# One ring of four PSUM banks, six buffered P pairs and reordered jobs in a causal attention kernel

### What is the reference?

```python
# per core: x (1, 1024, 256); 16 heads of 64; biases b_in, b_out
xn = layernorm(x)
proj = xn @ W_in.T + b_in              # q, k, v: 16 heads x 64 each
q, k = rope(q, sin, cos), rope(k, sin, cos)
att = where(tril, q @ k.T * 64 ** -0.5, -inf)
y = softmax(att) @ v                   # per head, 1024 x 64
attn = concat_heads(y) @ W_out.T + b_out
x_prev = shift xn down by one row
r = sigmoid((mu_r * xn + (1 - mu_r) * x_prev) @ W_r)
kk = (mu_k * xn + (1 - mu_k) * x_prev) @ W_k
ffn = r * (relu(kk) ** 2 @ W_v)
out = x + attn + ffn
```

### Which lines change?

The banks of `m_ps` join `g_ps` in one ring of four, which every job but scores and P.V takes in turn, the maxima too. P gets six pairs of tiles, a pair holding both heads of a step, the first key block too; the cut and the add on GpSimd work on a pair, with the first add of a half writing `acc` from two pairs. The chunks of the maxima are reordered so that the second chunk of a row takes the first's maximum along, and the join of maxima is gone. The jobs stand at other steps of the unit: output projections 0 and 1 in the unit itself, row sums of the first half at step 6 of it, P.V last in each step, and the feed-forward blocks in the last two units. The rope products are taken for each projection by itself. In the beginning the first weights are loaded ahead of the other constants, the layer norm's statistics are split from the rest, and the bias matmul reads the bias by broadcast.

```diff
-P_BUFS = 4
+PAIRS = 6
+BANKS = 4
...
-CHUNKS = [(h, t, lo) for h in range(2) for t in range(NT) for lo in range(0, P * (t + 1), HALF)]
+FAR = NT // 2
+CHUNKS = [(h, t, lo) for h in range(2)
+          for t, lo in ([(t, 0) for t in range(FAR, NT)] + [(t, 0) for t in range(FAR)] + [(t, HALF) for t in range(FAR, NT)])]
+
+
+def on_diagonal(n):
+
+    half, j, h = TILES[n]
+    return P * j >= HALF * half
+
+
+def adds_through(step):
+
+    unit, s = divmod(step, STEPS)
+    if step < 0:
+        return 0
+    done = [sum(TILES[2 * i][1] > 0 for i in range(k + 1)) for k in range(STEPS)]
+    return unit * done[-1] + done[s + int(TILES[2 * s][1] == 0)]
...
-FFN_AT = ((0, "ffs"), (2, "ffx"), (4, "ffk"), (7, "ffr"), (9, "ffv"))
-
-FFN_BESIDE = {NP - 3: 2, NP - 2: 3}
-
-
-MAX_COUNT = (0, 0, 1, 1, 3, 3, 1, 4, 4, 4, 3, 0)
+FFN_AT = ((0, "ffs"), (1, "ffx"), (4, "ffk"), (7, "ffr"), (8, "ffv"))
+
+FFN_BESIDE = {NP - 2: 2, NP - 1: 3}
+
+
+MAX_COUNT = (0, 0, 1, 4, 2, 3, 4, 2, 2, 4, 2, 0)
...
+def values(u, first, count):
+
+    return [("pv", dict(n=n, u=u)) for n in range(2 * first, 2 * first + 2 * count)]
 
 
 def slot(u):
 
     has_prev, has_next, has_after_next, has_third = u > 0, u + 1 < NP, u + 2 < NP, u + 3 < NP
     pu, nu, nnu = u - 1, u + 1, u + 2
-    v_steps = [("vproj", dict(k=2 * (u % 2) + k, u=u - u % 2 + 2)) for k in range(2)] if u - u % 2 + 2 < NP else []
-    at_step = {s: [] for s in range(STEPS)}
-    at_step[0] += v_steps[1:]
-    if u % 2 and u + 3 < NP:
-        at_step[4].append(("wvload", dict(u=u + 3)))
-        at_step[8].append(("wv", dict(u=u + 3)))
+    work = {s: [] for s in range(STEPS)}
+    late = {s: [] for s in range(STEPS)}
+    v_jobs = [("vproj", dict(k=2 * (u % 2) + k, u=u - u % 2 + 2)) for k in range(2)] if u - u % 2 + 2 < NP else []
+    if has_after_next:
+        for half, (first, second) in enumerate(((0, 1), (7, 8))):
+            work[first].append(("proj", dict(half=half, part=0, u=nnu)))
+            work[second] += [("proj", dict(half=half, part=1, u=nnu)), ("radd", dict(half=half, u=nnu))]
+        work[6].append(("hi", dict(half=0, u=nnu)))
+        work[6].append(("lo", dict(half=0, u=nnu)))
+        work[10].append(("hi", dict(half=1, u=nnu)))
+        work[11].append(("lo", dict(half=1, u=nnu)))
+    if has_third:
+        work[0].append(("wload", dict(u=u + 3)))
+        work[9].append(("whi", dict(u=u + 3)))
+        work[10].append(("wlo", dict(u=u + 3)))
     if u in FFN_BESIDE:
         for s, kind in FFN_AT:
-            at_step[s].append((kind, dict(f=FFN_BESIDE[u])))
+            work[s].append((kind, dict(f=FFN_BESIDE[u])))
+    work[2] += v_jobs[:1]
+    work[11] += v_jobs[1:]
+    if u % 2 and u + 3 < NP:
+        work[8].append(("wvload", dict(u=u + 3)))
+        work[11].append(("wv", dict(u=u + 3)))
     if has_prev:
-        at_step[1] += [("sum", dict(half=1, u=pu)), ("norm", dict(half=1, u=pu))]
-        for k, s in enumerate((4, 5, 9, 10)):
-            at_step[s].append(("oproj", dict(k=k, u=pu)))
+        for s, k in ((5, 2), (6, 3)):
+            work[s].append(("oproj", dict(k=k, u=pu)))
+        late[2] += [("sum", dict(half=1, u=pu)), ("norm", dict(half=1, u=pu))]
+    for s, k in ((9, 0), (10, 1)):
+        work[s].append(("oproj", dict(k=k, u=u)))
     if not has_next:
-
-        at_step[7] += [("sum", dict(half=0, u=u)), ("norm", dict(half=0, u=u))]
-        at_step[10] += [("oproj", dict(k=k, u=u)) for k in range(2)] + [("store", dict(k=k)) for k in range(2)]
-    if has_after_next:
-        for half, (first, second, added) in enumerate(((2, 3, 4), (5, 6, 7))):
-            at_step[first] += [("proj", dict(half=half, part=0, u=nnu))]
-            at_step[second] += [("proj", dict(half=half, part=1, u=nnu)), ("rope", dict(half=half, u=nnu))]
-            at_step[added] += [("radd", dict(half=half, u=nnu))]
-        at_step[5].insert(0, ("hi", dict(half=0, u=nnu)))
-        at_step[6].insert(0, ("lo", dict(half=0, u=nnu)))
-        at_step[10].append(("hi", dict(half=1, u=nnu)))
-    if has_third:
-        at_step[0].append(("wload", dict(u=u + 3)))
-        at_step[7].append(("whi", dict(u=u + 3)))
+        work[11] += [("store", dict(k=k)) for k in range(2)]
+    if has_next:
+        work[11].append(("mt", dict(u=nu)))
+    if has_prev:
+        late[0] += values(pu, STEPS - 1, 1)
+    for s in range(1, STEPS):
+        late[s] += values(u, s - 1, 1)
+    late[6] += [("sum", dict(half=0, u=u)), ("norm", dict(half=0, u=u))]
     ev = []
     if has_next:
-        ev += [("operands", dict(u=nu))]
-    ev += v_steps[:1]
-    if has_prev:
-        ev += last_values(pu)
-        ev += [("sum", dict(half=0, u=pu)), ("norm", dict(half=0, u=pu))]
+        ev.append(("operands", dict(u=nu)))
     for s in range(STEPS):
-        qk = [("qk", dict(n=n, u=u)) for n in (2 * s, 2 * s + 1)]
-        pv = [("pv", dict(n=n, u=u)) for n in (2 * s - 2, 2 * s - 1)] if s else []
-
         count = MAX_COUNT[s] if has_next else 0
         maxima = [("max", dict(idx=sum(MAX_COUNT[:s]) + k, u=nu)) for k in range(count)]
-        places = (qk[:1], qk[1:], at_step[s], pv)
-        for place, work in enumerate(places):
-            ev += work
-            if place >= len(places) - count:
-                ev.append(maxima.pop(0))
-    if has_next:
-        ev.append(("mt", dict(u=nu)))
-    if has_third:
-        ev.append(("wlo", dict(u=u + 3)))
-    if has_after_next:
-        ev.append(("lo", dict(half=1, u=nnu)))
+        ev.append(("qk", dict(n=2 * s, u=u)))
+        ev += maxima[:1]
+        ev.append(("qk", dict(n=2 * s + 1, u=u)))
+        ev.append(("cut", dict(n=2 * s + 1, u=u)))
+        if s:
+            ev.append(("add", dict(n=2 * s - 1, u=u)))
+        elif has_prev:
+            ev.append(("add", dict(n=2 * STEPS - 1, u=pu)))
+        ev += maxima[1:2] + work[s] + maxima[2:] + late[s]
     return ev
...
+    ev = [("xload", dict(half=0)), ("wload", dict(u=0)), ("xload", dict(half=1)), ("turns", {}), ("wvload", dict(u=0)), ("weights", {})]
+    ev += [("stats", dict(half=0)), ("ln", dict(half=0))] + weights_of(0)[1:] + [("stats", dict(half=1))]
+    ev += [("xt", dict(half=0, c=c)) for c in range(CK)] + [("ln", dict(half=1))]
+    ev += proj(0, 0) + [half_("radd", 0, 0)] + [("xt", dict(half=1, c=c)) for c in range(CK)] + [("wv", dict(u=0))]
+    ev += [half_("hi", 0, 0), half_("lo", 0, 0)] + proj(1, 0) + [half_("radd", 1, 0)]
+    ev += weights_of(1) + [v(0), half_("hi", 1, 0), half_("lo", 1, 0), ("operands", dict(u=0)), ("spread", {}), ("ffs", dict(f=0)), ("ffx", dict(f=0))]
+    ev += [v(1), ("bo", {})] + proj(0, 1) + [half_("radd", 0, 1), ("ffk", dict(f=0)), ("ffr", dict(f=0)), v(2)]
+    ev += mx(0, 4) + [half_("hi", 0, 1), half_("lo", 0, 1), ("xb", {})] + mx(4, 6)
+    ev += proj(1, 1)[:1] + mx(6, 8) + proj(1, 1)[1:] + [half_("radd", 1, 1)] + mx(8, 12)
...
-            e.bank = before["g_ready"] % 2
-            e.bank_reader, e.bank_read = g_read[-2] if len(g_read) >= 2 else ("bo_ready", 0)
+            e.bank = before["g_ready"] % BANKS
+            e.bank_reader, e.bank_read = g_read[-BANKS] if len(g_read) >= BANKS else ("bo_ready", 0)
             reader = G_JOBS[kind]
-            g_read.append((reader, before[reader] + (2 * f["part"] + 2 if kind == "proj" else 1)))
+            g_read.append((reader, before[reader] + (2 if kind == "proj" else 1)))
         if kind == "qk":
-            half, j, h = TILES[e.n]
-            if j == 0:
-
-                e.acc_free = last_sum[half]
-            else:
-                e.p_slot = len(p_tiles) % P_BUFS
-                e.pv_free = p_tiles[-P_BUFS] if len(p_tiles) >= P_BUFS else 0
-                e.acc_taken = len(p_tiles) - P_BUFS + 1
-                p_tiles.append(before["qk_done"] + 1)
+            step = STEPS * e.u + e.n // 2
+            e.pv_free = 2 * (step - PAIRS) + 2
+            e.acc_taken = adds_through(step - PAIRS)
+        if kind == "add":
+            e.acc_free = last_sum[TILES[e.n][0]]
...
-                    ins = mm(g[:, 0:D], y_sb[:, P * p:P * p + P], wo_sb[:, p, :],
+                    ins = mm(g[:, 0:D], bv_sb[:, p:p + 1].broadcast_to([P, P]), wo_sb[:, p, :],
...
-                if (h, t, lo) == (0, 0, 0):
+                if e.idx == 0:
                     pe.wait_ge(operands_h0, e.before("operands_h0"))
-                elif (h, t, lo) == (1, 0, 0):
+                elif e.idx == len(CHUNKS) // 2:
                     pe.wait_ge(operands_h1, e.before("operands_h1"))
 
-                pe.wait_ge(max_done, at_least(e.counted["max_done"] - 1))
-                m = m_ps[e.idx % 2]
+                g = job(e)
                 width = max(min(P * (t + 1) - lo, HALF), 256)
-                mm(m[:, 0:width], q1[s][:, h, P * t:P * t + P], k1[s][:, h, lo:lo + width], start=True, stop=True)\
-                    .then_inc(max_scores, 1)
+                done(e, mm(g[:, 0:width], q1[s][:, h, P * t:P * t + P], k1[s][:, h, lo:lo + width], start=True, stop=True))
...
-                if j == 0:
```

(172 more changed lines are left out.)

17 lines of the change are left out of this document (3 added, 14 removed).

### What did one profiled run look like?

One profiled execution on the slowest core, in us unless ns is written; L12 is line 12 of the kernel. 1 busy time (PEld: TensorE's weight loads), 2 busy tenths in 40 slices (PEclk: granted clock), 3 DMA queues, 4 the chain that ended last, 5 costly groups with the idle time before them and its releaser, 6 DMA issues.

```text
span 437.8 us, 5983 instructions; the slowest of 8 cores (432.8 to 437.8 us)
## 1 busy us (share of the span) xinstructions
PE 372.4 (85%) x1672; PEld 229.8 (53%) x1672; DVE 241.1 (55%) x534; ACT 164.4 (38%) x317; POOL 258.9 (59%) x352
## 2 busy tenths in 40 slices
PE   1178468799879997899899979998999989989974
PEld 1167346575446644664566446644675636644442
DVE  5377277327744774277737762787477735551121
ACT  2323231333344333432353336323635353534411
POOL 4023910237785588357855785578567866675680
PEclk9999776899999999999999999999999999998996
DMA  7700930192018400840085008400840074000011
GB/s 210 211 24 20 238 80 0 33 212 70 1 32 192 115 1 14 194 108 0 7 192 140 2 0 195 119 1 12 188 94 0 0 179 111 1 2 1 0 49 48
DMA packets 17776, 33.89 MB, mean 77 GB/s; under 512 B 4176, under 2 KB 11344, under 8 KB 17744
## 3 DMA queue, kind: packets, MB, share of 16 engines
q1 hardware_dynamic: 17360, 32.47, 30.8%
q0 software_dynamic: 384, 1.05, 1.0%
HBM read 7.22 MB, written 1.05 MB: 19 GB/s over the span
## 4 chain that ended last, share of the span: by engine, by line
PE 48%; POOL 18%; issue 14%; DVE 6%; SPq 6%; ACT 4%; DMA 3%; POOLq 1%; ACTq 0%; DVEq 0%
POOL acc L893 13%; PE y_ps L523 9%; PE g_ps L452 6%; PE m_ps L483 6%; PE st_ps L507 6%; PE st_ps L508 5%; PE g_ps L542 4%; PE g_ps L531 4%; POOL p_sb L878 3%; PE g_ps L466 3%; SPq L937 3%; ACT p_sb L654 2%; POOL rope L869 2%; DMA w_raw<-wqk 1%; PE g_ps L559 1%
## 5 line engine op out<-in xcount | busy, mean ns | idle before, releaser
L893 POOL TENSOR_TENSOR acc<-acc,p_sb 128x512 f32<-128x512 f32 (+3 forms) x160 | 160.0, 1023 | 31.0 <-PE y_ps L523 24.4
L654 ACT ACTIVATE p_sb<-st_ps 128x512 f32<-128x512 f32 (+3 forms) x160 | 71.1, 469 | 152.1 <-POOL acc L893 79.2
L483 PE MATMUL m_ps<-k,q 128*128 128x512 f32 (+1 forms) x192 | 81.4, 439 | 17.1 <-DVE row_max L807 9.9
L803 DVE CUSTOM_DVE_ANT_0 masked<-m_ps,mask_b 128x128 bf16<-128x128 f32 (+3 forms) x128 | 61.3, 487 | 44.6 <-PE m_ps L483 44.6
L507 PE MATMUL st_ps<-q,k 128*128 128x512 f32 (+1 forms) x192 | 70.4, 371 | 9.1 <-ACT p_sb L654 4.4
L483 PEld LDWEIGHTS m_ps<-k,q 128*128 128x128 f32 x192 | 36.9, 193 | 73.9 <-issue 28.8
L523 PE MATMUL y_ps<-p_sb,v 128*64 128x512 f32 (+3 forms) x320 | 68.2, 488 | 7.8 <-ACT p_sb L654 5.0
L508 PE MATMUL st_ps<-q,k 65*128 65x512 f32 (+1 forms) x192 | 66.0, 349 | 0.0
L878 POOL TENSOR_SCALAR_AFFINE_SELECT p_sb<-p_sb 128x128 f32<-128x128 f32 x112 | 35.9, 326 | 43.4 <-ACT p_sb L654 42.7
L807 DVE TENSOR_REDUCE row_max<-m_ps 128x1 f32<-128x512 f32 x64 | 44.0, 688 | 24.1 <-PE m_ps L483 23.0
L507 PEld LDWEIGHTS st_ps<-q,k 128*128 128x128 f32 x192 | 36.2, 189 | 35.1 <-issue 15.8
(11 more groups left out here) (81 smaller groups left out, 482.0 us busy)
## 6 DMA issues: line engine op xcount, KB each, us to landing
q<-parts SPq DMA_DIRECT2D x92, 128.0 KB, 2.4
k<-parts SPq DMA_DIRECT2D x92, 128.0 KB, 2.4
w_raw<-wqk SPq DMA_DIRECT2D x8, 256.0 KB, 3.3
out_acc<-x SPq DMA_DIRECT2D x2, 512.0 KB, 5.1
wo_sb<-wo SPq DMA_DIRECT2D x1, 1024.0 KB, 11.2
wv_raw<-wv SPq DMA_DIRECT2D x4, 256.0 KB, 4.2
out<-out_acc SPq DMA_DIRECT2D x4, 256.0 KB, 2.2
cos_sb<-cos_t SPq DMA_DIRECT2D x1, 512.0 KB, 7.7
```

The costliest lines, as they stand in the source:

```text
L483: mm(m[:, 0:width], q1[s][:, h, P * t:P * t + P], k1[s][:, h, lo:lo + width], start=True, stop=True)\
L654: A(probs(e), st_ps[e.n % 2][:, c0:HALF], ACT.Exp, scale=SCALE).then_inc(exp_done, 1)
L803: ins = nc.vector.tensor_tensor_reduce(out=masked[:, e.idx % 2, 0:width], in0=m_ps[e.idx % 2][:, 0:width], in1=mask_b[:, HALF - width:HALF ...
L893: tt(a, a, probs(e), ALU.add).then_inc(acc_done, 1)
```

### What were the times without the change?

| | |
|---|---|
| time, median of 2 runs | 440.06 us (439.64 to 440.47) |
| profiled execution, its own time | 439.5 us |
| its span, slowest core (all: 432.8 to 437.8) | 437.8 us |
| PE busy | 372.4 us (85%) |
| PEld busy | 229.8 us (53%) |
| DVE busy | 241.1 us (55%) |
| ACT busy | 164.4 us (38%) |
| POOL busy | 258.9 us (59%) |
| mean granted clock of TensorE, by core | 0.958 to 0.969 |
| chain that ended last | PE 48%, POOL 18%, issue 14%, DVE 6%, SPq 6% |

### What happened to the run time?

Change in run time: +5.6%.

The changed kernel takes 465.29 us (median of 11 runs) against 440.2 us before (10 runs). Some executions of any of these kernels have cores at a lower granted clock and take longer, so the ratios here compare the others: 1.056, 95% interval 1.053 to 1.059. It is slower, and the forecast of 402 us had the wrong sign.

What follows compares the result with a forecast made beforehand. It took GpSimd's row sums to pace the first part of each middle unit and dense TensorE work the rest. 440 - 31 - 5 - 5 = 399 us, taken as 402 for unseen lags, range 385 to 424.

Steps and rivals of the forecast that it cites:

- The step that failed: In the middle units: the change leaves TensorE's work as it is, and GpSimd no longer sets the average pace.
- The size of the gain from more P tiles: In seven units: twelve P tiles in six pairs let adds lag by five steps; 4.5 us each, 31 us.
- The adds' own work: On GpSimd: 80 adds of double width cost 140 to 160 us, against 160.0 us in 160 instructions.
- The sum of 16 to 17 us: TensorE's work in a middle unit's GpSimd part: seven steps, one projection and a dozen short maxima, instead of 22 us.
- The last unit: It stays with GpSimd; merged cuts and a start of P.V sums that does not block exp give 5 us.
- The start: The first projection's weights, loaded first, leave the layer norm as the limit: 5 us.
- The ring of four banks: Removes part of the waits for maxima, a few us, but maxima queue behind jobs ScalarE reads; nothing counted.
- The strongest way to slower: Late paired cuts hold up P.V on the diagonal, 0.8 us in each of 64 steps: about 450 us; slower 0.04.

### Why was the prediction wrong?

**The main cause.** The kernel got 25 us slower because, at each change of unit, the row-sum matmul came to wait for an add that it doesn't need. The changed source waits for all adds that stand before it in the job list, and the reordering had put the first add of the next unit there. GpSimd comes to that add only after the cut that follows the exponentials of the new unit's third step, and in five of the seven places after 2.6 us of rope sums too. TensorE idled 23.0 us in seven such places, one at each change of unit. With that one wait made exact the kernel took 436.1 and 442.6 us instead of 465.3, level with the 440.2 us before, with the idle time gone and none in its place; the median span of four cores was 428 us, against 458 to 459 in the changed kernel and 434 before. What is lost beyond the 23 us fits the granted clock, which was 0.62 of 2.4 GHz in the 4 us behind one such stall and 1.00 before it; that this part is the clock's was read from the trace, not tried alone.

**The step that failed: that the change leaves TensorE's path as it was and only frees it.** The prediction priced work (fewer and wider adds, more P tiles) and took over the waits unchanged. It read the buffers and didn't ask of each moved job what it waits for at its new place. Two moved jobs, both at the change of unit, show what that missed. The row sums are the first. The second is the transpose of the maxima, which feeds the next unit's first scores through ScalarE and a DMA: it was set last in the unit, only a 0.65 us P.V covers the trip, and TensorE idled 14.6 us in seven places. Moving it ahead of the V projection cut this from 14.3 to 2.8 us in the kernel with the exact wait and brought that to 430.5 us, 0.9725 of the time before. But the move was worth only 3 to 8 us, as TensorE's waits for the DMAs that lay out the next operands grew from 4.2 to 14.1 us. The DMA of the maxima took 1.8 us from issue to landing, for 16 rows of 128 numbers. The Trainium skill, "DMA: Bandwidth & Descriptors", section "Anatomy of one DMA — SWDGE (gpsimd) path", has a fixed part of about 2.0 us; its case is GpSimd's path and this one SyncE's, and the measured 1.8 us is near it.

**The size of the gain from more P tiles: too large, as these waits did not set the pace.** It was put at 31 us over the seven units from the first to the last transpose of maxima, on the ground that for half of each unit the chain of waits ran through GpSimd and that TensorE had 16 to 17 us of work in 22 us. The adds' own work was forecast at 140 to 160 us and came to 136.8. With ten P tiles in the old kernel and the adds left as they were, 79 us of ScalarE's waits went away, but the seven units gained only 8.8 us. In the old kernel the profile has TensorE busy 286.6 of the 306.5 us of these units, so with its work unchanged its idle time left 19.9 us to gain there, not 31. TensorE's own timeline would have said so: in the stretch where the chain ran through GpSimd, from 196 to 217.7 us, it stood idle for 0.82, 0.52 and 0.82 us, and nearly all the rest was matmuls end to end. The sum of 16 to 17 us was too low; it counted seven steps, one projection and the maxima, and left out two output projections (about 0.9 us each) and the V projection (1.4 us) that the timeline shows in the same stretch. A chain that runs through an engine says that this engine ended last there, not that the others had slack to give.

**The last unit.** The forecast was 5 us less. More P tiles alone gave 4.2 us in the old kernel. In the changed one the last unit took 8.3 us more (56.8 against 48.5), with a feed-forward block moved into it, a stall of 3.33 us before the row sum, and a granted clock of 0.77 against 0.86. With the wait of the row sums made exact it took 52.1 us, so 4.7 of the 8.3 us were that wait's. How the rest divides was not tried.

**The start.** The forecast was 5 us from loading the first weights ahead; the first transpose of maxima came at 77.1 instead of 82.8 us, 5.7 us earlier. The kernel with the exact wait, and the one with the earlier transpose of the maxima as well, have the same beginning and came there at 80.3 and 79.1 us, the old kernel with ten P tiles at 85.6 instead of 82.8. So the size held within a scatter of about 3 us; it was not tried alone.

**The ring of four banks.** The prediction counted nothing for it, as its two effects might cancel. They don't: with maxima back in two banks of their own, and with the exact wait and the earlier transpose in both, the kernel took 436.4 us instead of 430.5 (0.989 and 0.9725 of the time before), with 21.3 us of TensorE's idle time before maxima that VectorE had not taken, against 5.0.

**The strongest way to slower was another one.** It named paired cuts that hold up P.V, at about 450 us. In the changed kernel TensorE waited 1.6 us in all for a cut before P.V. Slower was right to fear, the mechanism wasn't there, and a chance of 0.04 for slower was far too small for a change that moves nearly every job in an in-order list.

**Open.** The granted clock is 0.94 to 0.95 in the profiled run of the kernel with the exact wait and the earlier transpose, against 0.96 to 0.97 before, with 14.1 us of waits for the operands' DMAs in it. Whether starting these DMAs earlier gives that back was not tried.

### What carries over to other kernels?

When a change reorders jobs in an in-order stream, go through every moved job and ask what count it waits for at the new place and what stands before that count on the engine that raises it; a wait of the form "all that came before me in the list" changes its meaning with the order. For each result that travels through other engines and a DMA to the next stage, add up the trip and see that as much independent work stands between. And before pricing a wait that a chain of waits shows, read the idle time of the bounding engine in the same stretch: here 79 us of ScalarE's waits were worth 12 us.

### What did the runs show of the hardware?

VectorE's subtraction of 128x1024 elements from two SBUF operands took 1.71 us on average before and 2.24 us after, with the same shape and count, and between 1.21 and 2.88 us singly in the changed kernel. GpSimd's cut of 128x256 took 0.41 us as a rule and up to 1.39. One such pair overlaps in the changed kernel, first VectorE, then GpSimd:

```profile
212.26 2.78 DVE L758 TENSOR_TENSOR parts<-rope,parts 128x1024 fp32r<-128x1024 f32 x1
```

```profile
212.14 1.82 POOL L882 TENSOR_TENSOR acc<-acc,p_sb 128x768 f32<-128x768 f32 x1
213.92 1.39 POOL L860 TENSOR_SCALAR_AFFINE_SELECT p_sb<-p_sb 128x256 f32<-128x256 f32 x1
```

The Trainium skill, "SBUF — State Buffer", section "Who interferes with whom", says that a VectorE instruction with two SBUF inputs contends with a GpSimd instruction that reads SBUF. The rows agree with it; no run here took the overlap away, so the cause stays argued.
